# Two constants ahead of the row blocks, the others on ACT's queue, tap tables behind the setup loop

### What does this kernel compute?

```python
def gnn(x, adj, W, b):                     # N = 4096, 256 features
    a = adj + eye(N)
    d = sum(a, axis=1) ** -0.5
    return relu((d[:, None] * a * d[None, :]) @ x @ W.T + b)

def ffn(x):                                # D_MODEL 512, D_INNER 1024, D_STATE 16, D_CONV 4
    h = x @ W_fc1.T + b_fc1
    u, z = split(h @ W_in.T)
    u = silu(causal_conv(u, conv_w) + conv_b)
    dt, B, C = split(u @ W_xproj.T)
    delta = softplus(dt @ W_dt.T + b_dt)
    # h_t = exp(delta_t * A) * h_(t-1) + delta_t * u_t * B_t ;  y_t = sum(h_t * C_t)
    y = (scan(...) + u * D) * silu(z)
    return y @ W_out.T @ W_fc2.T + b_fc2

x = x + gnn(layernorm(x), adj, W, b)
x = x + ffn(layernorm(x))
```

### What was edited?

`winT` and `bfc1` are loaded first, with a semaphore of their own, and SyncE goes on to the loop's loads. The other constants are issued by ACT. TensorE's bias products wait for the two alone, and its wait for the others stands behind those products. VectorE's work on constants (the sign of A, the tap tables) stands behind the setup loop.

```diff
+        first_landed = sem("first_landed")
...
+        FIRST = [
+            (bfc1, t["bfc1"]),
+            (winT, t["winT"].rearrange("(m p) e -> p m e", p=P)),
+        ]
         CONSTS = [
-            (winT, t["winT"].rearrange("(m p) e -> p m e", p=P)),
             (wfc1, t["wfc1"].rearrange("(m p) f -> p m f", p=P)),
-            (bfc1, t["bfc1"]),
...
         def _(sp):
             sp.sem_inc(out_stored, 32)
-            for dst, src in CONSTS:
-                sp.dma_start(dst, src).then_inc(const_landed, 16)
-            sp.wait_ge(pool_const, 4)
-            for dst, src in PADDED:
-                sp.dma_start(dst, src).then_inc(const_landed, 16)
+            for dst, src in FIRST:
+                sp.dma_start(dst, src).then_inc(first_landed, 16)
+
             with sp.Fori(0, NJ // SETUP_SLOTS) as jp:
...
+            for dst, src in CONSTS:
+                act.dma_start(dst, src).then_inc(const_landed, 16)
+            act.wait_ge(pool_const, 4)
+            for dst, src in PADDED:
+                act.dma_start(dst, src).then_inc(const_landed, 16)
             act.wait_ge(const_landed, CONST_ALL)
...
-            pe.wait_ge(const_landed, CONST_ALL)
-            pe.wait_ge(pool_const, 6)
+            pe.wait_ge(first_landed, 16 * len(FIRST))
 
             dst = fill_a()
             for c in range(2 * CT):
...
             mm.then_inc(a_full, 1)
+            pe.wait_ge(const_landed, CONST_ALL)
+            pe.wait_ge(pool_const, 6)
+
...
             dve.sem_inc(rows_free, 2)
-            dve.wait_ge(act_const, 1)
-            nc.vector.tensor_scalar(amat[:], amat[:], -1.0, None, ALU.mult).then_inc(dve_const, 1)
...
-            for i in range(CT):
-                for c in range(TAPS):
-                    nc.vector.tensor_scalar(taps_w[:, i, c, :], fold, convw[:, i, c:c + 1], None, ALU.mult).then_inc(dve_const, 1)
-
             me.per = 2 * SETUP_SLOTS
             with dve.Fori(0, NJ // SETUP_SLOTS) as jp:
...
                 me.leave(NJ // SETUP_SLOTS)
+            dve.wait_ge(act_const, 1)
+            nc.vector.tensor_scalar(amat[:], amat[:], -1.0, None, ALU.mult).then_inc(dve_const, 1)
...
+            for i in range(CT):
+                for c in range(TAPS):
+                    nc.vector.tensor_scalar(taps_w[:, i, c, :], fold, convw[:, i, c:c + 1], None, ALU.mult).then_inc(dve_const, 1)
             me.per = 3 * TB
```

More of the change, by code:

```diff
@@ L1204, in _ @@
                 me.leave(NJ // SETUP_SLOTS)
+            dve.wait_ge(act_const, 1)
+            nc.vector.tensor_scalar(amat[:], amat[:], -1.0, None, ALU.mult).then_inc(dve_const, 1)
+            dve.wait_ge(const_landed, CONST_ALL)
+            dve.wait_ge(pool_const, 6)
+            nc.vector.tensor_tensor(fold, ident[:, 0:CG], ident[:, CG:2 * CG], ALU.add).then_inc(dve_const, 1)
+            for c in range(2, TAPS):
+                dve.wait_ge(dve_const, c)
+                nc.vector.tensor_tensor(fold, fold, ident[:, c * CG:(c + 1) * CG], ALU.add).then_inc(dve_const, 1)
+            dve.wait_ge(dve_const, TAPS)
+            for i in range(CT):
+                for c in range(TAPS):
+                    nc.vector.tensor_scalar(taps_w[:, i, c, :], fold, convw[:, i, c:c + 1], None, ALU.mult).then_inc(dve_const, 1)
             me.per = 3 * TB
```

### Where does the old version spend its time?

The page is one execution under the profiler, slowest core; times in us unless marked ns, Lnnn a source line. Parts: engine busy times, 40 slices in busy tenths (PEclk is TensorE's granted clock), DMA queues, the critical chain, the costliest instruction groups (busy, mean ns, idle before and its releaser), DMA issues. The chain is left out here.

```text
span 2372.3 us, 31216 instructions
## 1 busy us (share of the span) xinstructions
PE 1916.2 (81%) x9224; PEld 1290.9 (54%) x9224; DVE 2204.7 (93%) x2548; ACT 1284.8 (54%) x2284; POOL 1672.8 (71%) x1395
## 2 busy tenths in 40 slices
PE   6998968887898879886988698878988677767676
PEld 5777625554556456554655465545655444445444
DVE  5678449999999999999999999999999999999997
ACT  0212257656665756565755566566657465656442
POOL 1111158878787879787977888787878797788773
PEclk9999989998899979997999799998999787967576
DMA  8999516761577146733674257615771144111110
GB/s 321 390 415 412 196 39 187 195 175 46 156 217 205 46 129 191 213 90 98 171 211 130 82 160 205 176 49 156 209 209 50 42 106 120 54 36 45 36 35 11
DMA packets 229703, 356.57 MB, mean 150 GB/s; under 512 B 27024, under 2 KB 147472, under 8 KB 224944
## 3 DMA queue, kind: packets, MB, share of 16 engines
q1 hardware_dynamic: 215584, 335.62, 46.7%
q10 hardware_dynamic: 13968, 19.16, 2.4%
HBM read 331.33 MB, written 23.34 MB: 150 GB/s over the span
## 5 line engine op out<-in xcount | busy, mean ns | idle before, releaser
L504 POOL TENSOR_TENSOR big<-big,bcast 128x512 f32<-128x512 f32 x1024 | 1296.4, 1277 | 377.7 <-DVE big L1263 376.4
L1263 DVE TENSOR_TENSOR_SCAN big<-decay,state,big 128x512 f32<-128x512 f32 x1024 | 1307.8, 1277 | 38.3 <-POOL big L504 24.2
L711 ACT ACTIVATE decay<-big,amat 128x512 f32<-128x512 f32 x1024 | 707.5, 691 | 798.6 <-DVE big L1263 789.2
L1027 PE MATMUL bank_t<-ident,big 128*128 128x128 f32 x4096 | 736.3, 309 | 378.9 <-DVE yT L1273 363.3
L1027 PEld LDWEIGHTS bank_t<-ident,big 128*128 128x128 f32 x4096 | 509.9, 155 | 821.1 <-DVE yT L1273 539.7
L1273 DVE SCALAR_TENSOR_TENSOR yT<-bank_t,ccol,yT 128x512 f32<-128x512 f32 x1024 | 746.6, 729 | 1.4 <-PE bank_t L1027 1.2
L934 PE MATMUL bank_g<-big,adj_r 128*128 128x256 f32 x1536 | 391.0, 388 | 0.0
L934 PEld LDWEIGHTS bank_g<-big,adj_r 128*128 128x128 f32 x1536 | 279.3, 194 | 50.1 <-issue 22.9
L961 PE MATMUL bank_a<-xlnT,win_c 128*128 128x512 f32 x512 | 273.2, 620 | 11.2 <-ACT big L641 10.4
L494 POOL TENSOR_TENSOR big<-big,th 128x512 f32<-128x512 f32 x128 | 163.4, 1277 | 31.0 <-ACT th L645 28.5
L466 POOL TENSOR_TENSOR ud<-ud,mhalf 128x1 f32<-128x1 f32 x32 | 17.6, 549 | 222.5 <-DVE ud L1200 222.5
(11 more groups left out here) (111 smaller groups left out, 1586.3 us busy)
## 6 DMA issues: line engine op xcount, KB each, us to landing
big<-in_adj SPq DMA_DIRECT2D x32, 2048.0 KB, 9.0
bcast<-b_scratch SPq DMA_DIRECT2D x256, 256.0 KB, 3.6
taps<-pre_scratch SPq DMA_DIRECT2D x224, 256.0 KB, 5.2
adj_r<-in_adjT SPq DMA_DIRECT2D x384, 128.0 KB, 3.2
big<-xw_scratch SPq DMA_DIRECT2D x384, 128.0 KB, 3.6
pre_scratch<-upre ACTq DMA_DIRECT2D x56, 256.0 KB, 5.9
adj_r<-in_adjT SPq DMA_DIRECT2D x32, 256.0 KB, 8.3
taps<-in_adjT SPq DMA_DIRECT2D x32, 256.0 KB, 8.9
```

The source lines that it names most:

```text
L504: nc.gpsimd.tensor_tensor(drive[:, unit % DRV_SLOTS, :], du[:, g * G + q, :], bcast[:, s % B_SLOTS, :], ALU.mult).then_inc(drive_ready, 1)
L711: nc.scalar.activation(decay[unit % DEC_SLOTS][:], delta[:, g * G + q, :], ACT.Exp, scale=amat[:, g * G + q, s:s + 1]).then_inc(decay_read ...
L1027: mm = nc.tensor.transpose(bank_t[b % T_BANKS][:, q * P:(q + 1) * P], hbuf[:, s % 2, q, b * P:(b + 1) * P], ident[:])
L1263: nc.vector.tensor_tensor_scan(hbuf[:, s % 2, q, :], decay[unit % DEC_SLOTS][:], drive[:, unit % DRV_SLOTS, :], state[:, s, g * G + q:g * ...
```

### How fast was the old version?

| what | value |
|---|---|
| timed runs | 2378.16 us (2374.92 to 2378.9) |
| profiled execution, its time | 2374.14 us |
| profiled execution, its span | 2372.3 us |
| TensorE busy | 1916.2 us (81%) |
| VectorE busy | 2204.7 us (93%) |
| ACT busy | 1284.8 us (54%) |
| GpSimd busy | 1672.8 us (71%) |

### What was predicted before the run?

The prediction took a chain through TensorE in the setup as the bound: bias products ending 3 to 4.5 us sooner, late constants leaving 0 to 3 us, tap tables free. From 2378.16 us it forecast 2377 us, range 2370 to 2385 us.

### Faster or slower?

About level: a run takes 0.19% more time than it did.

The changed kernel took 2381.34 us (median of 20 runs, 2376.04 to 2385.08) against 2376.89 us for the kernel before on the same chip: 4.45 us more, ratio 1.0019 with a 95% interval of 1.0012 to 1.0026. It is slower, by a small amount that is clear of the noise. The time lies inside the predicted range, and the change within the 0.2% that had the chance of 0.60, but the forecast of 2377 us was a small gain on 2378.16 us and the measured change is a loss.

A forecast was written before the change was run, and what follows sets the result against it.

The forecast's parts named there:

- the 0.2% that had the chance of 0.60: Whole kernel: the case that the time changes by no more than 0.2% either way, chance 0.60.
- TensorE's start in the setup reaches the end nearly one to one: Setup loop: it runs at VectorE's pace, so what TensorE gains at its start shortens the kernel by nearly as much.
- `winT` lands at 14.5 to 16 us, and the bias products end 3 to 4.5 us sooner: Start of setup: bias products no longer wait for other constants, take 27.46 us and end at 42 to 43.5 us.
- The other constants land at 40 to 50 us, which leaves 0 to 3 us of that gain: Before the zeroing products: they still wait for all constants, landing at 40 to 50 us; 0 to 3 us gain left.
- It ends slower if the small packets take turns with the large ones: Constants' loading: landing near 56 us, kernel 10 us later at 2388 us; slower by over 0.2% had chance 0.22.
- Moving the tap tables costs nothing: Behind the setup loop: the tap tables' 4.76 us fall into VectorE's 14.61 us of idling, at no cost.
- Row blocks that land sooner gain nothing by themselves: Setup loop: the loop's pace follows TensorE's start, so earlier row blocks alone bring no gain.

The follow-up runs named there:

- the second trace: The changed kernel run and profiled once more, with no edit, against the kernel before: 2380.24 us against 2376.1 us, ratio 1.0019.

### Why was the prediction wrong?

The cause of the slower time is that TensorE's zeroing products, which follow the bias products and stand ahead of TensorE's part of the setup loop, wait for the last small constant on ACT's queue. It landed at 47.7 us in one trace and at 52.7 us in another, while TensorE had been ready at about 43.2 us. The products began at 46.55 us before the change, so they come 1.1 to 6.1 us later, and the measured loss is 4.45 us (ratio 1.0019, interval 1.0012 to 1.0026). With the same change and the same queue, but a wait for only the three constants that the loop uses, they began at 42.90 us and the kernel took 2371.82 us against 2376.1 us for the kernel before.

- *TensorE's start in the setup reaches the end nearly one to one.* Right in the main. Where the start of the zeroing products moved by -5.05 us (the other constants put on SyncE's queue behind `winT`), -3.65 us (a wait for three constants only), +1.13 and +6.12 us (two traces of the changed kernel), the chunks behind the loop began 5.55 and 3.25 us sooner and 2.34 and 7.60 us later. Single executions scatter by some us around this, as VectorE waits now and then for a row block in the loop. With the constant `wx` laid out in longer rows the start moved by -3.48 us, and in the one execution that was profiled the chunks began 2.00 us later, while the median time fell by 5.4 us. With the tap tables moved alone the start moved by +0.26 us and the chunks of the profiled execution by +1.81 us, while the median time fell by 2.3 us.
- *`winT` lands at 14.5 to 16 us, and the bias products end 3 to 4.5 us sooner.* Right: they began at 15.87 and 15.66 us, took 27.46 us, and ended 3.4 to 3.6 us sooner.
- *The other constants land at 40 to 50 us, which leaves 0 to 3 us of that gain.* This term was mis-sized, and it turned the sign. I scaled the landing of a 128 KB store, 5.4 us, by volume and took off a guess for overlap, which gave a middle of 45 us; the traces have 47.7 and 52.7 us. The sum went by that middle: the upper end of the term, 50 us, already lies 3.5 us behind the old start of 46.55 us and would have been a loss. What sets the landing is the number of packets. By the shapes the constants on ACT's queue have 2848 rows, 1024 of them in `wx` with 256 B each, and the trace adds 16 completion records of 4 bytes for each of the 12 transfers: 3040 packets. From 16 to 44 us the trace counts 2304 packets on ACT's queue and 2139 on SyncE's, for 0.87 MB and 10.16 MB: about one for one, whatever their size. With the 519 from 2 to 16 us that is 2823 by 44 us, so 217 were still to come, and 259 in the second trace: the last constant could not land by 44 us, and it came 4 and 9 us behind that. The test was to give `wx` the same bytes in 128 rows of 2 KB: the last constant then landed at 39.7 us, TensorE did not wait, and the kernel took 2371.05 us against 2376.47 us. The Trainium skill says in "DMA: Bandwidth & Descriptors", section "Queues, rings and completion order", that each DMA engine goes round the queues that have work, a packet at a time. The trace agrees on the turns (2304 and 2139). The same section of the Trainium skill gives such a packet as typically 9 to 17 descriptors; in the records here a turn looks like a single row, as the last rows of `wx` in the second trace came 0.63 us apart beside row-block packets of 0.61 us each.
- *It ends slower if the small packets take turns with the large ones.* This mechanism, given as the way to the other side, is what happened, at about half the size that was named (a landing at 56 us, 10 us lost; measured 47.7 and 52.7 us, 4.45 us lost). The prediction had the right mechanism as its rival and did not count the packets in order to decide between the two.
- *Moving the tap tables costs nothing.* Right: with that move alone the kernel took 2373.8 us against 2376.1 us (ratio 0.9991, interval 0.9982 to 1.0000), and behind the loop VectorE still idled 9.12 us after them.
- *Row blocks that land sooner gain nothing by themselves.* Right: in the changed kernel VectorE's first row sum was 3.84 us sooner and the loop ended later; with the constants on SyncE's queue ahead of the row blocks it was only 0.22 us sooner, and the kernel took 5.8 us less than before (2370.29 against 2376.1 us).

The last constant landed 5 us apart in two executions of the same kernel. In the later one 190 of the 192 completions had come by 47.2 us, and the last small rows then followed one by one, 0.63 us apart, beside 16 KB packets of a row block. What stays open is why a few rows fell behind in that execution and not in the other.

### What carries over to other kernels?

A transfer that something waits for should not be put on a second queue beside large transfers when it comes in many small rows: put it ahead of them on their own queue (here 5.8 us under the kernel before), split the wait so that only what is needed next is waited for (4.3 us under), or lay it out in longer rows (5.4 us under). All three had the tap tables moved as well; that move alone measured 2.3 us under, with an interval that reaches 1.0000, so a part of each gain may be its. To forecast when it lands, count its packets against those of the other queue, not its bytes: here each small one went with about one of the large ones. And follow the join: a load that comes sooner helps only as far as the next wait that gathers several loads.

### What did the runs show of the hardware?

Two hardware queues shared the 16 DMA engines about one packet for one packet, 2304 to 2139 from 16 to 44 us, although one queue's packets were on average twelve times larger (10.16 MB over 2139 is 4.7 KB, 0.87 MB over 2304 is 0.38 KB). At the tail of the second trace this shows packet by packet: rows of 256 B came 0.63 us apart, about the 0.61 us of one 16 KB packet. The issuing engine is held up as well: ACT's issue of its last constant took 14.04 us behind a transfer of 1024 rows, and 0.56 us in the kernel in which that transfer had 128 rows. Behind the same 1024 rows on SyncE's queue, ahead of the row blocks, the issue took 2.30 us.
